# Selective scan stage: turned ssm projection, normalisations moved to ScalarE, side tasks in a new order

## The edit

PLAN, BEHIND and the tasks they name are changed. The ssm projection makes its 64 rows on partitions and 256 tokens along the free axis; the mean squares come from a matmul with a constant 64x64 matrix, the roots from ScalarE's Ln and Exp, and one VectorE instruction multiplies. The silu of xc is applied in the eviction of each pair of convolved blocks. Both layernorms are applied by ScalarE with a scale and a shift that VectorE makes. The gated y is written to z's buffer. The store of the result has a task of its own.

```diff
PLAN = {
-        0: [("out_part", 0), ("norm", 0)], 1: [("dt", 2), ("out_part", 1), ("y", -1), ("norm_apply", 0)],
+        0: [("out_part", 0), ("silu_z", 0), ("norm", 0)], 1: [("dt", 2), ("out_part", 1), ("y", -1), ("norm_apply", 0)],
         2: [("out_part", 2), ("turn", 0)], 3: [("out", 0), ("turn", 1)], 4: [("x_first", 0)],
-        5: [("dt", 3), ("x", 0), ("y", 0), ("out_apply", 0)], 6: [("out_part", 4), ("conv_first", 0)],
-        7: [("out_part", 5), ("conv", 0)], 8: [("x_first", 1)], 9: [("dt", 4), ("x", 1), ("y", 1)],
-        10: [("conv_first", 1)], 11: [("conv", 1)], 12: [("out_part", 6), ("x_first", 2)],
-        13: [("out", 1), ("dt", 5), ("x", 2), ("y", 2)], 14: [("conv_first", 2)],
-        15: [("conv", 2), ("x_first", 3)], 16: [("x", 3)], 17: [("dt", 6), ("conv_first", 3), ("y", 3)],
-        18: [("conv", 3)], 19: [("silu_x", 0), ("out_apply", 1)], 20: [("ssm_first", 0)],
-        21: [("dt", 7), ("ssm", 0), ("y", 4)], 22: [("z_first", 0)], 23: [("z", 0)], 24: [("ssm_apply", 0)],
-        25: [("turn_ssm", 0), ("y", 5)], 26: [("dt", 8), ("z_first", 1)], 27: [("z", 1)],
-        28: [("z_first", 2)], 29: [("dt", 9), ("z", 2), ("y", 6)], 30: [("z_first", 3), ("z", 3)],
-        31: [("silu_z", 0)],
+        5: [("dt", 3), ("x", 0), ("y", 0)], 6: [("conv_first", 0)], 7: [("conv", 0), ("out_scale", 0)],
+        8: [("x_first", 1), ("out_apply", 0)], 9: [("dt", 4), ("x", 1), ("y", 1)],
+        10: [("conv_first", 1)], 11: [("conv", 1)], 12: [("x_first", 2)],
+        13: [("dt", 5), ("x", 2), ("y", 2)], 14: [("conv_first", 2)], 15: [("conv", 2)],
+        16: [("x_first", 3)], 17: [("dt", 6), ("x", 3), ("y", 3)], 18: [("conv_first", 3)],
+        19: [("conv", 3)], 20: [("out_part", 4)],
+        21: [("ssm_first", 0), ("ssm", 0), ("dt", 7), ("y", 4)], 22: [("ssm_mean", 0), ("out_part", 5)],
+        23: [("out_part", 6)], 24: [("ssm_apply", 0), ("z_first", 0)],
+        25: [("z", 0), ("out", 1), ("y", 5)], 26: [("dt", 8), ("z_first", 1)], 27: [("z", 1)],
+        28: [("z_first", 2)], 29: [("dt", 9), ("z", 2), ("y", 6), ("out_scale", 1)],
+        30: [("z_first", 3), ("z", 3), ("out_apply", 1)], 31: [("out_store", 0)],
     }
     SLOTS = DC * G
     AHEAD = {"pool": 3, "act": 2, "dve": 0, "pe": 0, "sp": 0}
-    BEHIND = {"act": {"turn": 1, "z": 1, "conv": 1, "turn_ssm": 1, "dt": 1}, "dve": {"ssm": 1, "out": 1},
-              "pool": {"ssm": 1, "out": 2, "dt": 1}, "pe": {}, "sp": {}}
+    BEHIND = {"act": {"turn": 1, "x": 1, "z": 1, "conv": 1, "ssm": 1, "ssm_mean": 1, "dt": 1},
+              "dve": {"out": 2}, "pool": {"out": 3, "dt": 1}, "pe": {}, "sp": {}}
...
+        rows_w = sb("norm_w", [RBC, 2])
+        norm_w, rms_eps = rows_w[:, 0:1], rows_w[:, 1:2]
         ident = sb("ident", [P, P])
-        minus_half = sb("minus_half", [P, TC * 4])
+        minus_half = sb("minus_half", [P, TC])
+        group_mean = sb("group_mean", [RBC, RBC])
...
+            X.memset(rms_eps[:], RMS_EPS).then_inc(consts_ready, 1)
+            X.memset(group_mean[:], 0.0).then_inc(consts_ready, 1)
...
+            X.memset(group_mean[0:R, 0:R], 1.0 / R).then_inc(consts_ready, 1)
+            X.memset(group_mean[R:RBC, R:RBC], 1.0 / N).then_inc(consts_ready, 1)
...
-            def ssm_norm(t, n):
-                b, _ = t
-                pool.wait_ge(ssm_squares, b + 1)
-                X.tensor_tensor(rms_inv[:].rearrange("p k s -> p (k s)"), rms[:].rearrange("p k s -> p (k s)"),
-                                minus_half[:], ALU.pow).then_inc(ssm_rms, 1)
...
-                X.tensor_tensor(xc[:, parity, j, :], xc[:, parity, j, :], z[:, parity, j, :], ALU.mult)\
+                X.tensor_tensor(z[:, parity, j, :], xc[:, parity, j, :], z[:, parity, j, :], ALU.mult)\
...
+            def norm_apply(t, n):
+
+                b, _ = t
+                act.wait_ge(shift_x, b + 1)
+                for k in range(TC):
+                    last = A.activation(x_in[:, k, :], x_in[:, k, :], ACT.Identity,
+                                        bias=shift[:, k:k + 1], scale=rstd[:, k:k + 1])
+                last.then_inc(xn_ready, 1)
+
+            def out_scale(t, k):
+                b, _ = t
+                normed = out_bank(b, k)[:, 0:H]
+                act.wait_ge(shift_out, b * TC + k + 1)
+                A.activation(normed, normed, ACT.Identity, bias=out_shift[:], scale=out_rstd[:])\
+                    .then_inc(out_normed, 1)
...
-                wait(act, y_used, (b - 2) * (DC // 2) + i + 1)
+                wait(act, y_ready, (b - 1) * DC)
                 bank = side_bank(b, ("conv", i))
                 for k in range(2):
                     j = 2 * i + k
-                    last = A.activation(xc[:, parity, j, :], bank[:, k * L:(k + 1) * L], ACT.Identity,
+                    last = A.activation(xc[:, parity, j, :], bank[:, k * L:(k + 1) * L], ACT.Silu,
                                         bias=conv_b[:, j:j + 1])
                 last.then_inc(front_read, 1)
+                A.preload_act_table_set(exp_and_ln)
...
-            def silu_x(t, n):
-                b, parity = t
-                act.wait_ge(front_read, b * NF + FRONT["conv", DC // 2 - 1] + 1)
-                A.activation(xc[:, parity, :, :], xc[:, parity, :, :], ACT.Silu).then_inc(xc_ready, 1)
-                A.preload_act_table_set(exp_and_ln)
...
+            def ssm_square(t, n):
+                b, _ = t
+                bank_full(b, ("ssm", 0))
+                A.activation(rms[:], side_bank(b, ("ssm", 0))[0:RBC, 0:L], ACT.Square).then_inc(front_read, 1)
+
+            def ssm_root(t, n):
+
+                b, _ = t
+                bank_full(b, ("ssm_mean", 0))
+                A.activation(rms[:], side_bank(b, ("ssm", 0))[0:RBC, L:2 * L], ACT.Ln, bias=rms_eps[:])\
+                    .then_inc(ssm_rms, 1)
+                act.wait_ge(ssm_rms, b * 2 + 1)
+                A.activation(rms[:], rms[:], ACT.Exp, scale=-0.5).then_inc(ssm_rms, 1)
...
-                for k in range(TC):
-                    after(V.tensor_scalar(x_in[:, k, :], x_in[:, k, :], mean_var[:, k, 0:1], rstd[:, k:k + 1],
-                                          ALU.subtract, ALU.mult))
-                dve.sem_inc(xn_ready, 1)
+                after(V.scalar_tensor_tensor(shift[:], mean_var[:, :, 0], -1.0, rstd[:], ALU.mult, ALU.mult))
+                dve.sem_inc(shift_x, 1)
...
-            def ssm_part(t, n):
-
-                b, _ = t
-                dve.wait_ge(front_done, b * NF + FRONT["ssm", 0] + 1)
-                wait(dve, front_done, (b - 1) * NF + FRONT["turn_ssm", 0] + 1)
-                bank = side_bank(b, ("ssm", 0))
-                after(V.tensor_copy(ssm[:], bank[:, 0:TC * RBC].rearrange("p (k e) -> p k e", k=TC)))
+            def ssm_apply(t, n):
+                b, parity = t
+                first_use(dve, t)
+                dve.wait_ge(ssm_rms, b * 2 + 2)
+                dve.sem_inc(pace, 1)
+                after(V.scalar_tensor_tensor(rbcT[:, parity, :], side_bank(b, ("ssm", 0))[0:RBC, 0:L], norm_w[:],
+                                             rms[:], ALU.mult, ALU.mult))
                 dve.sem_inc(front_read, 1)
-                after(V.tensor_tensor(square[:], ssm[:], ssm[:], ALU.mult))
-                after(V.reduce_sum(rms[:], square[:].rearrange("p k (s n) -> p k s n", n=N), AX_X))
-                after(V.tensor_tensor(rms[:, :, 0], rms[:, :, 0], rms[:, :, 1], ALU.add))
-                after(V.tensor_scalar(rms[:, :, 0], rms[:, :, 0], N / R, None, ALU.mult))
-                after(V.tensor_copy(rms[:, :, 1], rms[:, :, 0]))
-                after(V.tensor_scalar(rms[:], rms[:], 1.0 / N, RMS_EPS, ALU.mult, ALU.add))
-                dve.sem_inc(ssm_squares, 1)
-
-            def ssm_apply(t, n):
-                b, _ = t
-                dve.wait_ge(ssm_rms, b + 1)
-                dve.sem_inc(pace, 1)
-                scale = rms_inv[:].rearrange("p k (s o) -> p k s o", o=1).to_broadcast([P, TC, 4, N])
-                after(V.tensor_tensor(ssm[:].rearrange("p k (s n) -> p k s n", n=N),
-                                      ssm[:].rearrange("p k (s n) -> p k s n", n=N), scale, ALU.mult))
-                dve.sem_inc(ssm_ready, 1)
...
-            def out_apply(t, k):
+            def out_scale(t, k):
                 b, _ = t
                 dve.wait_ge(rstd_out, b * TC + k + 1)
                 dve.sem_inc(pace, 1)
+                after(V.scalar_tensor_tensor(out_shift[:], out_mean_var[:, 0:1], -1.0, out_rstd[:],
+                                             ALU.mult, ALU.mult))
+                dve.sem_inc(shift_out, 1)
+
+            def out_apply(t, k):
+                b, _ = t
+                dve.wait_ge(out_normed, b * TC + k + 1)
+                dve.sem_inc(pace, 1)
                 normed = out_bank(b, k)[:, 0:H]
-                after(V.tensor_scalar(normed, normed, out_mean_var[:, 0:1], out_rstd[:], ALU.subtract, ALU.mult))
...
-                    pe.wait_ge(xc_ready, b + 1)
```

(96 more changed lines are left out.)

## What the kernel has to compute

```python
x, z = split(layernorm(h) @ in_proj_w)                 # 512 -> 2 x 1024
xc = silu(causal_conv(x, conv_w, K=4) + conv_b)
ssm_p = einsum('bdl,ed->ble', xc, x_proj_w)            # 1024 -> 32 + 16 + 16
dt_r, Bm, Cm = (rmsnorm(part, w) for part in split(ssm_p, [32, 16, 16]))
dt = softplus(dt_r @ dt_proj_w + dt_bias)
state = exp(dt * A) * state + dt * Bm * xc             # along the 256 tokens
ys = sum over states of state * Cm
y = (ys + D_param * xc) * silu(z)
out = y @ out_proj_w                                   # then layernorm, and + h
```

## The kernel as it stood

| what | value |
| --- | --- |
| median of 3 runs | 1974.34 us (1964.24 to 1978.55) |
| profiled execution | 1968.41 us, its span 1966.6 us |
| busy share of the span | TensorE 86%, its weight loads 58%, VectorE 78%, ScalarE 46%, GpSimd 46% |
| busy in the 100 us from 1250 us | TensorE 89.96, VectorE 86.52, ScalarE 58.16, GpSimd 66.11 us |
| matmul summing the states, L1276 | 2048 instructions, 515.6 us busy |
| granted TensorE clock | 0.95 of full speed over the span, 1.00 from 1250 to 1350 us |

### Profiler output for the unedited kernel

One profiled execution on the slowest core, in us unless ns is written; L12 is line 12 of the kernel. 1 busy time (PEld: TensorE's weight loads), 2 busy tenths in 40 slices (PEclk: granted clock), 3 DMA queues, 4 the chain that ended last, 5 costly groups with the idle time before them and its releaser, 6 DMA issues. The chain is left out here.

```text
span 1966.6 us, 22163 instructions
## 1 busy us (share of the span) xinstructions
PE 1696.2 (86%) x6418; PEld 1139.4 (58%) x6418; DVE 1537.9 (78%) x2341; ACT 898.9 (46%) x1914; POOL 896.6 (46%) x686
## 2 busy tenths in 40 slices
PE   8999999999944889898998898898898898765797
PEld 4454445444423667676676677677576677542653
DVE  5778877788853198988988888989889989895555
ACT  3243434334301366646646656656656556551311
POOL 1111111111110267666657657667667667772111
PEclk9999999999966899899999999999999999998889
DMA  8000100000002200300200300202103002001201
GB/s 294 18 27 17 33 17 17 32 16 22 11 11 74 96 2 1 108 1 12 108 1 11 110 0 22 98 0 74 47 1 104 15 11 97 0 22 47 85 27 59
DMA packets 40014, 86.05 MB, mean 44 GB/s; under 512 B 8336, under 2 KB 9616, under 8 KB 39888
## 3 DMA queue, kind: packets, MB, share of 16 engines
q1 hardware_dynamic: 39888, 84.60, 12.3%
HBM read 71.75 MB, written 12.85 MB: 43 GB/s over the span
## 5 line engine op out<-in xcount | busy, mean ns | idle before, releaser
L1009 POOL TENSOR_TENSOR c_state<-c_dtx,c_B_all 128x1024 f32<-128x1024 f32 x256 | 600.8, 2357 | 113.8 <-PE c_y L1276 109.2
L1170 DVE TENSOR_TENSOR_SCAN c_decay<-c_decay,c_state 128x1024 f32<-128x1024 f32 x256 | 586.5, 2291 | 82.3 <-ACT c_decay L1072 44.7
L1276 PE MATMUL c_y<-c_state,c_ident 128*128 128x256 f32 x2048 | 515.6, 397 | 126.5 <-DVE c_state L1172 126.5
L1072 ACT ACTIVATE c_decay<-c_dt,c_A_neg 128x256 f32<-128x256 f32 x1024 | 426.1, 464 | 261.7 <-DVE c_state L1172 257.4
L1276 PEld LDWEIGHTS c_y<-c_state,c_ident 128*128 128x128 f32 x2048 | 394.5, 197 | 219.2 <-DVE c_state L1172 152.0
L1172 DVE TENSOR_TENSOR c_state<-c_decay,c_C_all 128x1024 f32<-128x1024 f32 x256 | 313.4, 1224 | 8.8
L1305 PE MATMUL c_front<-c_xnT,c_in_proj 128*128 128x256 f32 x976 | 237.2, 388 | 16.1 <-ACT c_xc L1103 11.2
L1305 PEld LDWEIGHTS c_front<-c_xnT,c_in_proj 128*128 128x128 f32 x976 | 183.9, 193 | 60.7 <-issue 16.0
L681 PE MATMUL a_down_bank<-a_w_down,a_actT 128*128 128x512 f32 x352 | 163.4, 614 | 4.1 <-ACT a_actT L595 4.1
L639 PE MATMUL a_mm<-a_w_up,a_xnT 128*128 128x512 f32 (+1 forms) x384 | 155.1, 554 | 0.0
L639 PE MATMUL a_mm<-a_w_gate,a_xnT 128*128 128x512 f32 (+1 forms) x384 | 153.2, 556 | 2.0 <-ACT a_xnT L542 2.0
(11 more groups left out here) (243 smaller groups left out, 1882.3 us busy)
## 6 DMA issues: line engine op xcount, KB each, us to landing
c_B_all<-bc_rows SPq DMA_DIRECT2D x32, 512.0 KB, 7.8
c_C_all<-bc_rows SPq DMA_DIRECT2D x32, 512.0 KB, 8.6
a_x_in<-x SPq DMA_DIRECT2D x16, 256.0 KB, 2.8
c_in_proj<-in_proj SPq DMA_DIRECT2D x2, 2048.0 KB, 15.3
a_x_res<-x SPq DMA_DIRECT2D x16, 256.0 KB, 2.7
x_after_router<-a_x_out SPq DMA_DIRECT2D x16, 256.0 KB, 2.1
c_x_in<-x_after_router SPq DMA_DIRECT2D x8, 512.0 KB, 10.9
c_x_res<-x_after_router SPq DMA_DIRECT2D x8, 512.0 KB, 11.2
```

Of the source, the lines that this page charges most:

```text
L1009: X.tensor_tensor(state[:, g, :].rearrange("p (n l) -> p n l", n=GN), a, B_all[:, parity, g * GN:(g + 1) * GN, :], ALU.mult).then_inc(inpu ...
L1072: last = A.activation(decay[g % 2][:, n, :], dt[:, j % 2, :], ACT.Exp, scale=A_neg[:, j, g * GN + n:g * GN + n + 1])
L1170: V.tensor_tensor_scan(hidden, hidden, state[:, g, :], 0.0, ALU.mult, ALU.add).then_inc(scanned, 1)
L1276: last = T_.matmul(y_bank[j % 2][:, 0:L], ident[:], state[:, g, n * L:(n + 1) * L], start=(g == 0 and n == 0), stop=(g == G - 1 and n == G ...
```

## Forecast, written ahead of the run

VectorE was taken to set the pace in the scan stage, at 141.4 us a batch. Savings of 10.6 us less 1.8 added left 8.8, taken as 7.3; eight batches gave 58 us less, 1916 us, range 1888 to 1950.

## Timing with the edit

New time over old: 0.9507, so faster.

| | before | after |
| --- | --- | --- |
| median | 1974.44 us | 1874.78 us (1873.62 to 1879.06, 4 runs) |
| ratio to before | | 0.9507, 95% interval 0.9479 to 0.9534 |
| profiled execution's span | 1966.6 us | 1872.8 us |

The forecast was 1916 us, 1888 to 1950.

The account below looks back on a forecast made before the run.

Parts of the forecast that it names:

- VectorE sets the pace: Scan stage: VectorE, idle only for short waits, takes 141.4 us a batch of 32 scans; TensorE's floor is roughly 127.
- Waits for the output projection: VectorE's waits for TensorE's output projection, 1.75 us twice a batch, were to go, having one slot more.
- Two normalisation passes: VectorE's layernorm passes, two over x at 1.23 us and two over the output bank at 0.81 a batch, go.
- The ssm chain: VectorE's seven small operations and one larger, with a 0.9 us wait, go: some 3 us a batch; one multiply comes.
- I let these two cancel: Scans' waits for decays, 6.4 us a batch, set against possible delays from four silu evictions; neither entered the sum.
- waits for decays, 6.4 us a batch: VectorE's scans wait for decays, much of it from ScalarE standing 5.2 us at the x copy, now a slot later.
- four silu blocks: ScalarE's four evictions a batch, 3.5 us in one block, each may hold up decays by up to a microsecond or two.
- the long silu: ScalarE's single long silu, whose removal was counted, with the later x copy, toward shorter waits for decays; no separate size.
- Discount from 8.8 to 7.3 us a batch: Net gain of 8.8 us a batch cut to 7.3 for TensorE's near floor and longer chains draining the last batches.

## Looking back

### Why the prediction had the direction and missed the size

The main cause of the 99.7 us is that VectorE stopped waiting. Over five batches in the trace of each kernel, it did 4.9 us less work a batch and stood 7.7 us less. The new order takes away its waits for decays (6.5 to 0.8 us a batch) and for the output projection (4.1 to 0.2), and the new ssm chain keeps new stops from taking their place. The order alone brought 39 us (1932.9 against 1971.9), the changed operations in the old order 29 us (1944.5 against 1973.7), both together 99.7. Some 31 us come only when both are there.

Point by point:

- **That VectorE sets the pace, with TensorE close behind at about 127 us a batch.** The second half is right, the first isn't shown. In the kernel before, TensorE was busy 127.3 us of a batch of 142.4 and VectorE 125.3. A batch now takes 129.7 us, with TensorE busy 124.4 and VectorE 120.4. So the 127 us were no firm floor, and by busy time TensorE is now the fuller.
- **Waits for the output projection, 3.5 us a batch, go with one slot more.** Right: 4.1 to 0.2 us in the traces of five batches.
- **Two normalisation passes leave VectorE, about 2.8 us a batch net of the shifts that replace them.** The rows bear it out as work, at 2.9. With both passes put back on VectorE, the kernel took 11.2 us more, 1.4 us a batch. The price was that of the old order, where a pass over x lasted 1.24 us; put back in the new order it lasts 0.86. In that trace VectorE has 2.65 us more work a batch and 0.76 us less idleness, so a batch is 1.9 us longer. With the changed operations in the old order the move brought next to nothing: VectorE then waited 2.6 us a batch for ScalarE's scaling, to which ScalarE came behind an x copy or a softplus.
- **The ssm chain (the small operations that normalise the ssm projection) gives 3 us less 0.5.** The sum was made from the durations of before, and leaves out a wait that the new chain brings. In the changed kernel VectorE saves 1.9 us of work on the chain and waits 3.3 us a batch for ScalarE's roots, so by the two traces the chain gives nothing. Yet with the old chain put back in the new order, in two placements, the kernel took 42 and 44 us more. The old chain costs VectorE 3.6 us a batch in the kernel before and 8.0 to 8.3 in these two. It goes from TensorE to VectorE, to GpSimd and back, and in each placement it is held at another of the stops. The term was mis-sized: about 4.5 us a batch by the rows, worth 5.4 in time. In the two kernels with the new order alone the chain cost 9.3 and 5.1 us a batch by the same sum, and their times are about 1 us apart, so such a sum doesn't give the time.
- **"I let these two cancel": waits for decays, 6.4 us a batch, against four silu blocks with two table loads each.** This is the step that failed most. The waits for decays went from 6.5 to 0.8 us a batch, so the silu blocks don't hold them up as feared. Nor was the long silu a cost in the steady batches: with it put back, a batch took 129.8 us against 129.7, and the whole 5.4 us more, which is not clear of the noise. What held up the decays was ScalarE standing for TensorE: with its x copy put back in the slot of the projection, the kernel took 17.2 us more. That one entry is a quarter of the 70 us that the order is worth with the changed operations (1944.5 to 1874.8).
- **Discount from 8.8 to 7.3 us a batch, eight batches.** Wrong way: 12.6 us a batch. By the rows, the decays' 5.7 us were missing from the 8.8, and the chain's 2.5 us, which the rows don't show, were in it: two errors of opposite sign. The first batch's front, which no scans hide, was in no term: it fell from 78.5 to 69.0 us. With the old chain put back it is 75.1, with the long silu 72.2, with the order alone 77.8 and with the changed operations in the old order 70.6, so this part belongs to the operations.

On the old chain's cost a page bears in one part. The Trainium skill (SBUF — State Buffer, "Who interferes with whom") says that a VectorE instruction with two SBUF inputs and a GpSimd instruction that reads SBUF exclude each other for a whole instruction. The traces agree: with the old chain put back, its square took 2.12 us in one placement and its multiply 2.31 in the other, in place of 0.29, each ending within 0.15 us of GpSimd's multiply. The new chain's one multiply over the rows takes 0.48 us every time in its trace, and of its three inputs one lies in PSUM.

What stays open: whether the old ssm chain has a better place in the new order than the three that were tried, how the 31 us divide among the operations, as the order was not run with the new chain and nothing else, and what the gated y in z's buffer is worth by itself.

### What to carry to other kernels

When an engine is nearly full and others wait a little in many places, look for side tasks at which an in-order engine stands for another's work of the same slot, and let it take them a slot later; the main work behind them is what is delayed. A helper chain that crosses from engine to engine is not priced by its rows in the old schedule: once the schedule is tight, each stop costs what the others are behind. Don't let a wait cancel against a new cost unless both are worked out, and count the first pass, where nothing hides the chain.

### What the runs showed of the hardware

Small VectorE operations on SBUF were stretched while a GpSimd multiply of 2.36 us was in flight: a 128x2 sum from 0.16 to 2.0 us on the mean of its group, a 128x128 multiply from 0.29 to 2.31. Four of the 128x2 sums took 1.87 to 2.14 us, and each ended within 0.03 us of GpSimd's multiply. Which operation is hit changes with the placement: the square in one kernel, the multiply in another, a 128x2 sum in a third. The changed kernel isn't free of it: its shift for the normalisation of x, 128x2, has 887 ns on the mean and 151 at least. The normalising pass over x has 1237 ns on the mean in the kernel before and 857 in the changed kernel with that pass put back, over five batches each. The scans kept 2.29 us and the multiplies by C 1.22 us in every kernel, with GpSimd busy beside them; their data lie partly in PSUM. By the same section of the Trainium skill, the instruction that starts first holds the port and the other waits. In the two timelines with the old chain put back GpSimd's multiply starts first, 0.37 and 0.17 us before VectorE's operation; the other case isn't shown here.
